# Products of constants in TensorE's waits, in the PSUM bank of the step that waits

## The edit

A table FILLS gives for 43 of the takes a number of fills. After such a take has waited for its bank, that many products of constants go to the bank: 128 partitions by 128 stationary columns, 512 moving columns, in bf16, both read from the tile of constants. The step's own first product starts the bank anew. In seven kinds of steps the take moves ahead of the wait for operands, so that the fills stand before this wait. Take 12 is the first maximum products of item 0, take 19 its first `rows1`, take 80 a context product of item 0; takes from 2282 on are in the last 70 us.

```diff
+FILLS = {
+    12: 118, 19: 7, 73: 2, 74: 2, 80: 8, 100: 2, 193: 1, 340: 1, 378: 4, 487: 1, 634: 1, 672: 4, 781: 1, 928: 1,
+    966: 4, 1075: 1, 1222: 1, 1260: 4, 1369: 1, 1516: 1, 1554: 4, 1663: 1, 1810: 1, 1848: 4, 1957: 1, 2104: 1, 2142:
+    4, 2251: 1, 2282: 10, 2288: 1, 2289: 1, 2315: 1, 2322: 3, 2324: 8, 2325: 2, 2334: 5, 2335: 3, 2336: 1, 2341: 4,
+    2343: 1, 2348: 1, 2350: 4, 2357: 2,
+}
...
-        self.firsts = iter(FIRST_BANKS)
+        self.firsts, self.fills = enumerate(FIRST_BANKS), None
...
     def take(self, pe, key, readers, count=1):
-        k = int(next(self.firsts))
+        i, k = next(self.firsts)
+        k = int(k)
...
         self.used[key] = (k, self.n[k], count)
+        for _ in range(FILLS.get(i, 0)):
+            self.fill(pe, self.view(k, 1))
         return self.view(k, count), self.full[k]
+
+    def fill(self, pe, bank):
+        pe.matmul(bank, *self.fills, start=True, stop=True)
...
+        constants = cf[:, :, :].bitcast(BF16).rearrange("p a n -> p (a n)")
+        banks.fills = constants[:, 0:P], constants[:, 0:T]
...
                         if kind == "qheads":
+                            bank, full = banks.take(pe, (b, "qT", l, t), [qt_r.at(b, n)])
                             pe.wait_ge(*sum_r.at(b, n))
-                            bank, full = banks.take(pe, (b, "qT", l, t), [qt_r.at(b, n)])
```

More of the change, by code:

```diff
@@ L442, in step @@
                         n, = a
+                        bank, full = banks.take(pe, (b, "xc", n), [sq_r[n].at(b, max(n, 1))] + [y_r[n].at(b, 1)] * (n < 2))
                         if n == 0:
@@ L449, in step @@
                             pe.wait_ge(*hsp_r.at(b, 2 * (n - 2) + 2))
-                        bank, full = banks.take(pe, (b, "xc", n), [sq_r[n].at(b, max(n, 1))] + [y_r[n].at(b, 1)] * (n < 2))
                         src = xT1 if n == 0 else (xT if n == 1 else hs)[s][:, :]
@@ L554, in step @@
                         l, t = a
+                        n = NT * l + t + 1
+                        lhs = hs[s][:, t * P:(t + 1) * P]
+                        bank, full = banks.take(pe, (b, "qkv", l, t), [t_r.at(b, 3 * n)], 2)
                         if t == 0:
@@ L557, in step @@
                             pe.wait_ge(*hsp_r.at(b, 2 * l + 1))
-                        n = NT * l + t + 1
-                        lhs = hs[s][:, t * P:(t + 1) * P]
-                        bank, full = banks.take(pe, (b, "qkv", l, t), [t_r.at(b, 3 * n)], 2)
                         pe.matmul(bank[:, 0:T], lhs, Wqkv[:, l, 0:T], start=True, stop=True)
@@ L566, in step @@
                         lhs = hs[s][:, t * P:(t + 1) * P]
+                        bank, full = banks.take(pe, (b, "v2", l, t), [v2_r.at(b, n)])
                         if t == 0:
@@ L569, in step @@
                             pe.wait_ge(*hsp_r.at(b, 2 * l + 1))
-                        bank, full = banks.take(pe, (b, "v2", l, t), [v2_r.at(b, n)])
                         pe.matmul(bank, lhs, Wqkv[:, l, 2 * T:3 * T], start=True, stop=True).then_inc(full, 1)
@@ L575, in step @@
                         if kind == "qheads":
+                            bank, full = banks.take(pe, (b, "qT", l, t), [qt_r.at(b, n)])
                             pe.wait_ge(*sum_r.at(b, n))
-                            bank, full = banks.take(pe, (b, "qT", l, t), [qt_r.at(b, n)])
                             src = t1[s][t % 3][:, 0:T]
                         else:
+                            bank, full = banks.take(pe, (b, "kT", l, t), [kt_r.at(b, n)])
                             pe.wait_ge(*rot_r.at(b, n))
-                            bank, full = banks.take(pe, (b, "kT", l, t), [kt_r.at(b, n)])
                             src = t1[s][t % 3][:, T:2 * T]
@@ L615, in step @@
                         n = NP2 * l + p
+                        bank, full = banks.take(pe, (b, "pv", l, p), [c2_r.at(b, n + 1)])
                         if p == 0:
@@ L618, in step @@
                             pe.wait_ge(*vb_r.at(b, 16 * 2 * (l + 1)))
-                        bank, full = banks.take(pe, (b, "pv", l, p), [c2_r.at(b, n + 1)])
                         pe.wait_ge(*pt_r.at(b, 2 * n + 2))
@@ L639, in step @@
                         n = 3 * l + c + 1
+                        bank, full = banks.take(pe, (b, "gate", l, c), [ge_r.at(b, n)])
                         if c == 0:
@@ L643, in step @@
                                 pe.wait_ge(prep_act, 10)
-                        bank, full = banks.take(pe, (b, "gate", l, c), [ge_r.at(b, n)])
                         pe.matmul(bank[0:cn_, :], W1[:, l, HID + c0:HID + c0 + cn_], y[s][:, :],
```

## What the kernel has to compute

```python
def reference(x, W_DKV, W_UK, W_UV, W_UQ, W_O, ..., c, wmod):        # x: (16, 512, 128)
    mod = (silu(c) @ wmod).reshape(16, 6, 1, -1)
    sa, ca, ga, sb, cb, gb = (mod[:, i] for i in range(6))           # ga, gb: at least 0.25 in size
    h = layernorm(x) * (1 + ca) + sa
    x = x + ga * attn(h)            # q = h@W_UQ; k, v = (h@W_DKV)@W_UK, ..@W_UV; causal softmax; @W_O
    h = layernorm(x) * (1 + cb) + sb
    return x + gb * ffn(h)

def ffn(x):                         # for each of 2 layers
    h = shift_token(x)
    q, k, v = split(h @ wqkv)
    q, k = rotary_xpos(l2norm(q) * q_scale, l2norm(k) * k_scale)
    x = x + local_attention(q, k, v) @ wo                # windows of 64, one window back
    a, g = split((layernorm(shift_token(x)) * lg + lb) @ w1 + b1)
    return x + (a * gelu(g)) @ w2 + b2
```

## Where the time went without the edit

| | |
|---|---|
| median of 3 runs | 2199.13 us (2196.61 to 2200.08) |
| the profiled execution | 2189.49 us, span 2187.7 us |
| TensorE busy | 1976.1 us, 90% of the span |
| ScalarE, VectorE, GpSimd busy | 73%, 69%, 38% |
| granted clock, 20 to 40 and 40 to 60 us | 0.68 and 0.64 |
| granted clock, 60 to 80, 80 to 110 and 110 to 200 us | 0.96, 0.84 and 0.93 |
| granted clock, 200 to 2000 us | 1.00 |
| granted clock, 2120 to 2140 and 2140 to 2160 us | 0.66 and 0.83 |
| TensorE busy in 2120 to 2140 us | 11.72 us |

### One profiled run, no edit

The page is one execution under the profiler, slowest core; times in us unless marked ns, Lnnn a source line. Parts: engine busy times, 40 slices in busy tenths (PEclk is TensorE's granted clock), DMA queues, the critical chain, the costliest instruction groups (busy, mean ns, idle before and its releaser), DMA issues.

```text
span 2187.7 us, 55556 instructions
## 1 busy us (share of the span) xinstructions
PE 1976.1 (90%) x22104; PEld 1100.1 (50%) x22104; DVE 1513.9 (69%) x2383; ACT 1602.3 (73%) x3947; POOL 838.6 (38%) x778
## 2 busy tenths in 40 slices
PE   5779999999999999999999999999999999999876
PEld 3344545555454554545455454555545455554533
DVE  3476686767768676776867678686766867677653
ACT  1557868787786878868687786878778687877754
POOL 1042526235251533525153352525425262452521
PEclk7889999999999999999999999999999999999998
DMA  4120301303030130303103030210303013030100
GB/s 134 24 40 2 64 17 28 53 19 52 12 58 22 23 58 19 52 12 54 27 19 58 23 52 12 43 37 19 57 18 57 13 30 46 19 52 7 35 6 23
DMA packets 63106, 76.15 MB, mean 35 GB/s; under 512 B 10630, under 2 KB 57856, under 8 KB 60800
## 3 DMA queue, kind: packets, MB, share of 16 engines
q1 hardware_dynamic: 62852, 72.60, 18.3%
HBM read 9.14 MB, written 4.19 MB: 6 GB/s over the span
## 4 chain that ended last, share of the span: by engine, by line
PE 62%; ACT 16%; DVE 9%; issue 5%; POOL 4%; DMA 1%; SPq 1%; DVEq 0%; ACTq 0%; POOLq 0%
PE ps L401 10%; ACT pr L773 7%; PE ps L534 5%; PE ps L634 5%; PE ps L625 4%; PE ps L561 4%; PE ps L654 4%; PE ps L562 4%; PE ps L645 4%; PE ps L420 4%; DVE nm L896 3%; PE ps L648 3%; PE ps L603 3%; PE ps L571 3%; PE ps L416 3%
## 5 line engine op out<-in xcount | busy, mean ns | idle before, releaser
L1038 POOL TENSOR_TENSOR pr<-pr 128x1024 f32<-128x1024 f32 x128 | 302.6, 2364 | 709.2 <-DVE pr L942 707.5
L773 ACT ACTIVATE pr<-ps,wb,inv 128x128 f32<-128x128 f32 x768 | 341.9, 488 | 5.7 <-DVE wb L959 5.5
L734 ACT ACTIVATE pr<-ps 128x1024 f32<-128x1024 f32 x320 | 309.9, 1029 | 43.4 <-PE ps L420 41.2
L896 DVE TENSOR_REDUCE nm<-ps 128x2 f32<-128x256 f32 (+2 forms) x384 | 313.0, 861 | 36.4 <-PE ps L420 34.2
L1060 POOL TENSOR_TENSOR pr<-pr,shares 128x512 f32<-128x512 f32 x192 | 200.1, 1049 | 297.4 <-DVE shares L974 296.3
L401 PE MATMUL ps<-cf,pr 128*128 128x128 f32 x1792 | 259.2, 280 | 57.7 <-POOL pr L1060 35.0
L401 PEld LDWEIGHTS ps<-cf,pr 128*128 128x128 f32 x1792 | 201.6, 142 | 149.4 <-issue 72.1
L935 DVE TENSOR_TENSOR pr<-ps,rot 128x1024 f32<-128x1024 f32 x128 | 156.8, 1225 | 137.3 <-ACT pr L746 132.4
L953 DVE TENSOR_REDUCE wm<-ps 128x8 f32<-128x1024 f32 x128 | 156.4, 1222 | 92.9 <-PE ps L603 91.8
L416 PE MATMUL ps<-cb 64*64 64x256 bf16 (+1 forms) x2560 | 174.7, 263 | 30.3 <-DVE nm L896 13.8
L746 ACT ACTIVATE pr<-ps 128x1024 f32<-128x1024 f32 x128 | 131.9, 1031 | 92.4 <-PE ps L562 56.0
(11 more groups left out here) (158 smaller groups left out, 3954.3 us busy)
## 6 DMA issues: line engine op xcount, KB each, us to landing
pr<-V SPq DMA_DIRECT2D x32, 512.0 KB, 5.2
queries<-early SPq DMA_DIRECT2D x224, 64.0 KB
keys<-early SPq DMA_DIRECT2D x224, 64.0 KB
pr<-V SPq DMA_DIRECT2D x32, 384.0 KB, 6.6
xn<-in_L_attn_x SPq DMA_DIRECT2D x16, 256.0 KB, 2.8
out<-hT SPq DMA_DIRECT2D x16, 256.0 KB, 2.3
queries<-mT SPq DMA_DIRECT2D x128, 4.0 KB
Wqkv<-in_L_ffn_wqkv SPq DMA_DIRECT2D x1, 1536.0 KB
```

What stands on the lines that cost most here:

```text
L734: act.activation(dst, src, ACT.Exp, scale=SC1).then_inc(ex_r[s], 1)
L773: ins = act.activation(P2[s][2 * (p % 3) + r][:, o:o + P], bank[:, r * T + o:r * T + o + P], ACT.Exp, scale=inv[s][:, t, h:h + 1], bias=wb ...
L896: ins = dve.tensor_reduce(nm[s][:, qt, h:h + 2], src[:, :, o:o + (qt + 1) * P], AX_X, ALU.max, negate=True)
L1038: pool.tensor_tensor(t1[s][t % 3], t1[s][t % 3], t2[s], ALU.add).then_inc(sum_r[s], 1)
```

## A guess before measuring

TensorE, in order and over 90% busy at full clock over most of the span, was taken to pass the start's delay to the end: 22 - 4.5 - 1.5 - 3.5 = +12, so 2211 us, 8 in 10 between 2203 and 2218.

## Measured

The kernel now needs 0.54% more time.

| | before | after |
|---|---|---|
| median | 2198.57 us (2196.61 to 2200.08, 4 runs) | 2210.6 us (2208.18 to 2212.35, 4 runs) |
| the profiled execution | 2189.49 us, span 2187.7 us | 2208.18 us, span 2206.4 us |
| TensorE busy | 1976.1 us, 90% | 2014.7 us, 91% |
| granted clock, mean of the span | 0.981 | 0.988 |

The ratio is 1.0054, with a 95% interval of 1.0037 to 1.0072: slower by 12 us, with TensorE busier and at a higher clock.

What follows compares the result with a forecast made beforehand.

Steps and rivals of the forecast that it cites:

- The price of the 118 fills: Ahead of item 0's first maximum product: fills take 26 to 28 us, ending near 67 us, some 22 us late.
- The nine fills at half clock: The first nine of the 118 fills might run at half clock, 0.44 us each, making about 28 us in all.
- Nothing else has work for the hole: While the 118 fills run, nothing else has work to use the hole, so the delay goes through to the end.
- The start gives back 4.5 us: Between 44.75 and 59 us, maxima, projections and folded weights run at full clock after the fills, saving some 4.5 us.
- The four small fills ahead of the context product: At the context product at 86.79 us, four small fills ahead may save 1 to 2 us; 1.5 entered the sum.
- The fills in the middle: about 0: Fills in the middle of the span fit in their waits, so they change the time by about 0.
- The tail gives back 3.5 us: Near the end, transpositions and similar pieces after idle time run at a fuller clock, saving 3.5 us.
- The bound of 5 us: Tail saving at most 5 us: some eight pieces of the chain, a transposition taking 1.12 us against 0.63 at full clock.

## Review

### Why the prediction was right in its sum, and where its terms missed

The prediction was 2211 us, measured were 2210.6; the kernel before took 2198.57. **The main cause of the slowdown is the one it named:** 118 fills stand ahead of the first maximum product of item 0, where TensorE had 5.35 us of idle time. They ran for 25.6 us, the product began at 65.67 us instead of 44.75, and 19 us of that reach the end: 23.2 us with these fills alone, less the 4.2 us that the rest of that kernel costs without any fill. Without these 118 fills the rest of the change is 6.0 us faster than the kernel before (2191.33 against 2197.33 us); with these alone it takes 2220.5 us.

- **The price of the 118 fills, 26 to 28 us, so 22 us late.** Right: 20.9 us late in the trace of the change. The nine fills at half clock, which were assumed, did not show there (granted clock 0.99 from 40 to 60 us, 0.217 us a fill), while in the run with the 118 alone the fills needed 27.1 us, with 0.89 granted from 40 to 60 us. The Trainium skill, "TensorE: Matmul & The Clock Gate", section "Wait — 56ns, not 53.3ns?", states 215.7 ns from start to start of products of 512 columns at full clock; the 0.217 us of this trace agree.
- **Nothing else has work for the hole.** Right: from 40 to 60 us VectorE and GpSimd ran no instruction.
- **The start gives back 4.5 us, as maxima, projections and folded weights that ran at half clock run at full.** Too much. From the first maximum product to item 0's residual it took 59.3 us before and 55.5 after, 3.7 less; without fills in the start that time was 57.8 to 60.3 us in three other traces, so the size is known to some 2 us only. Part of what was counted did not run at half before:

```profile
53.23 1.40 PE L515 MATMUL ps<-W,cf 128*128 128x341 f32 x4
...
58.34 1.12 PE L478 MATMUL ps<-early,Wk 128*128 128x512 f32 x2
```

The folded weights took 1.40 us before and 1.39 after, and this projection was at full clock already, where the 128x512 product at 46.07 us took 2.07. And part of the chain is VectorE's maxima, which took the same on both chains (three of them 2.34 us).
- **The four small fills ahead of the context product give back 1.5 us.** This step was wrong. There are no fills ahead of it: none stands between 72 and 122 us, and take 80, with eight fills, is a transposition of keys in the feed-forward part, at 139.68 us. The context product behind 3.23 us of idle time took 4.47 us before and 3.84 after, but 2.35 in a second trace of the unchanged kernel, so no run shows this term: the product's clock differs from one execution to the next without any fill.
- **The fills in the middle: about 0.** True of the fills, and yet a step failed here, because the stretch was priced by the fills alone. The items are 129.28 us apart with the middle's fills alone, with the 118 alone, and without any fill (129.20 to 129.23 with the whole change; the 0.07 us between are not explained), where the unchanged kernel has 129.00. What costs is the other half of the change, the takes moved ahead of the waits for operands: with the takes moved and no fill the kernel took 4.2 us more than before, with a 95% interval of 0.05% to 0.42%, or 1 to 9 us; with the 43 fills of the middle it took 4.4 us more, with 22 fills ahead of the first maximum product 3.6. The traces show 0.2 to 0.28 us more an item, and one place where 0.2 us arise: in the second layer of the feed-forward part the first step that produces q and k starts 0.05 us after its operand is ready in the unchanged kernel and 0.25 us after it with the takes moved. Why that order of waits issues the product later is not shown.
- **The tail gives back 3.5 us.** Too little. From item 15's residual to the end it took 162.0 us before and 157.2 with the tail's fills. Beside the traces with the takes moved and no fills in the tail, 165.4 to 167.4, these fills are worth 8 to 10 us; some of that pays for the moved takes. (The bound of 5 us was not its rows' either: eight pieces that take 1.12 us in place of 0.63 give 3.9.)

The differences to before of the runs nearly add up: the moved takes 4.2 us, the 118 fills 23.2 - 4.2 = 19.0 on top, the other 111 fills -6.0 - 4.2 = -10.2; together 13.0 us, where 12.0 were measured. The prediction had 22 - 4.5 = 17.5 for the 118 fills, nothing for the moved takes and -1.5 - 3.5 = -5 for the other fills. (Its sum is 12.5, written as 12.) So the direction and the main cause were understood, but that the net came out within 1 us is luck: some 6 us of cost too little and 5 us of return too little cancelled.

What stays open: how the 10 us that the 111 fills give back divide between the start and the tail was read from traces, not timed by itself. The middle's share was timed: its 43 fills alone (4.4 us over before) against no fill at all (4.2) make no difference.

### What to carry to other kernels

Work that is put into a wait has to be measured against that wait in the trace: 26 us of fills into 5.35 us of idle time were a 21 us delay here, of which 19 were still there at the end. A fill can pay where a real wait of the chain is followed by TensorE's own work at half clock, as in this kernel's tail, which took 157.2 us with fills and 162.0 in the unchanged kernel. And price what carries the fills too: to make room for them, waits were put in another order in all 16 items, and that alone cost 4.2 us, about a third of the final slowdown of 12. Check as well where a fill really stands in the trace, and look at two traces of the unchanged kernel before a slow product is put down as something to win.

### What the runs showed of the hardware that was not expected

In the start, which products meet the half clock differs between executions of one kernel: in two traces of the unchanged kernel the same context product, behind the same 3.23 us of idle time, took 4.47 us at a granted clock of 0.50 and 2.35 us at 1.00, and the folded weights took 1.40 us at 0.96 and 2.61 at 0.50.

The middle of a run is not even: between items 129.0 or 129.3 us apart there are single ones of 130.2 to 132.0 us, at other places in each trace, one to three in most and six in the run with the middle's fills alone. In most of them the granted clock dips; in the kernel after, around the item of 130.64 us:

```profile
825.00:845.00 20.00, 17.37 (x191) 7.69 (x193) 16.26 (x25) 12.00 (x16) 0.00 (x0) 0.91 0.10 28
```

TensorE was busy 17.37 of 20 us in this stretch, and the granted clock was 0.91, with 1.00 in the 20 us on either side. The fills of the middle did not keep such dips away. The kernel before, profiled again, had one long item (130.62 us) without a dip in its rows, so the clock is not the only cause. Steps of this size go some way to explain why executions of the unchanged kernel lie between 2188 and 2208 us; that was not tried.
